# A decoder's causal attention written anew: scores once in fp32, score products of two steps alternating between the halves of the array's rows

**Profile.** The page is one execution under the profiler, slowest core; times in us unless marked ns, Lnnn a source line. Parts: engine busy times, 40 slices in busy tenths (PEclk is TensorE's granted clock), DMA queues, the critical chain, the costliest instruction groups (busy, mean ns, idle before and its releaser), DMA issues. The chain is left out here.

```text
span 2207.9 us, 44797 instructions
## 1 busy us (share of the span) xinstructions
PE 1499.2 (68%) x16948; PEld 1058.8 (48%) x16948; DVE 1416.3 (64%) x3287; ACT 877.3 (40%) x1764; POOL 930.9 (42%) x1096
## 2 busy tenths in 40 slices
PE   4799999999999568888853058830426777753280
PEld 1466666666666435555542047830314555543170
DVE  4688888888896458887865035434455766754354
ACT  2344444444444246666622023310215766741330
POOL 3656465474470312222244700047234665661506
PEclk9999999999999679998965579975757887875595
DMA  2000000000000101111043112222221111104422
GB/s 88 1 9 4 10 10 4 10 9 5 10 4 7 39 24 49 28 37 40 18 138 105 52 40 70 64 56 63 73 74 32 27 46 28 32 21 143 148 69 72
DMA packets 161303, 97.10 MB, mean 44 GB/s; under 512 B 53059, under 2 KB 147821, under 8 KB 160964
## 3 DMA queue, kind: packets, MB, share of 16 engines
q1 hardware_dynamic: 154948, 82.02, 13.2%
q0 software_dynamic: 6144, 12.22, 1.8%
HBM read 52.57 MB, written 33.55 MB: 39 GB/s over the span
## 5 line engine op out<-in xcount | busy, mean ns | idle before, releaser
L639 POOL TENSOR_TENSOR own_full<-own_rot 128x512 f32<-128x512 f32 x128 | 162.6, 1270 | 160.6 <-DVE own_rot L714 151.0
L1177 POOL DMA_INDIRECT mix_got<-results,mix_fetch x96 | 94.9, 988 | 280.6 <-DMA results<-mix_yo 253.3
L741 DVE TENSOR_REDUCE cross_negmax<-cross_scores 128x4 f32<-128x512 f32 x256 | 173.7, 679 | 34.5 <-PE cross_scores L449 34.1
L265 POOL TENSOR_TENSOR cross_pl<-cross_pf,cross_ph 128x512 f16<-128x512 f32 x128 | 147.6, 1155 | 89.7 <-ACT cross_pf L576 89.1
L575 ACT ACTIVATE cross_ph<-cross_scoresT 128x512 f16<-128x512 f32 x256 | 152.9, 597 | 65.5 <-PE cross_scoresT L491 56.9
L489 PE MATMUL cross_scoresT<-cross_qk,cross_kblock 128*128 128x128 f16 x1024 | 164.8, 240 | 0.0
L491 PE MATMUL cross_scoresT<-cross_maxT,cross_sel 128*128 128x128 bf16 x1024 | 164.7, 240 | 0.0
L631 POOL TENSOR_TENSOR own_qkl<-own_full,own_qkh 128x512 f16<-128x512 f32 x128 | 157.7, 1235 | 0.0
L576 ACT ACTIVATE cross_pf<-cross_scoresT 128x512 f32<-128x512 f32 x256 | 152.8, 597 | 0.0
L553 ACT CAST own_qkh<-own_full 128x512 f16<-128x512 f32 x128 | 79.1, 618 | 158.8 <-POOL own_full L639 156.9
L380 PE MATMUL cross_attended<-cross_vl,cross_ph 128*128 128x9 f16 x1024 | 104.8, 171 | 50.4 <-DVE cross_att L751 46.0
(11 more groups left out here) (332 smaller groups left out, 5812.3 us busy)
## 6 DMA issues: line engine op xcount, KB each, us to landing
mix_stage<-in_mix_w SPq DMA_DIRECT2D x48, 256.0 KB
cross_kblock<-cross_krows SPq DMA_DIRECT2D x64, 128.0 KB
slots<-mix_blank SPq DMA_DIRECT2D x14, 512.0 KB, 6.1
mix_xg<-slots SPq DMA_DIRECT2D x56, 128.0 KB
results<-mix_yo SPq DMA_DIRECT2D x56, 128.0 KB, 1.8
cross_xin<-after SPq DMA_DIRECT2D x16, 256.0 KB, 3.3
cross_cin<-in_ctx SPq DMA_DIRECT2D x16, 256.0 KB, 3.4
after<-cross_xout SPq DMA_DIRECT2D x64, 64.0 KB, 1.5
```

The source lines that it names most:

```text
L265: ops.tensor_tensor(pl[g][:], pf[g % 2][:], ph[g][:], ALU.subtract).then_inc(s_plow, 1)
L639: nc.gpsimd.tensor_tensor(full[g % 2][:], rot[g % 2][0][:], rot[g % 2][1][:], ALU.add)\
L741: nc.vector.tensor_reduce(negmax[bb % 2][:, HU * seat(g):HU * seat(g) + HU], scp[g % 2][:].rearrange("p (h t) -> p h t", h=HU), AX.X, ALU. ...
```

**Timings so far.**

- median of 3 runs: 2192.21 us (2181.61 to 2193.36)
- profiled execution, span from first to last instruction: 2207.9 us; the page gives no other time of it
- PE busy: 1499.2 us (68%)
- PEld busy: 1058.8 us (48%)
- DVE busy: 1416.3 us (64%)
- ACT busy: 877.3 us (40%)
- POOL busy: 930.9 us (42%)
- mean granted PE clock: 0.831 of full speed

**Task.**

```python
q, k, v = x @ wq.T + bq, x @ wk.T + bk, x @ wv.T + bv
q, k = _rope(q, k)         # x * cos + rotate(x) * sin; rotate: (-x2, x1) of neighbouring features
p = softmax(q @ k.T / sqrt(64) with later positions masked)
x1 = layernorm(x + (p @ v) @ wo.T + bo)
```

**Patch.** A new function `own_attention_pass` takes the place of the first call; cross-attention and all later passes are as before. What it does:

- Projections and values stay in three fp16 products; v, q, k, p and the attended values are kept in fp32, and scores, attend and output products are fp32.
- q and k are projected once. DVE multiplies a piece by sine (`crossed`) and cosine (`straight`), two DMAs copy odd partitions of `crossed` to even ones of `swapped` and the reverse, POOL adds. Three buffers each. 16 pieces in a quad, one a step, 20 steps ahead of the unit that is attended.
- Scores are computed once, with the mask first. At each even step PE issues the scores of two units: 2 causal products and 8 fp32 products over 64 rows, which go in turn to the lower half (first unit, bank 0) and the upper half (second unit, bank 1).
- ACT exponentiates each head's 128x128 with the maximum as bias and the sum beside it, DVE takes the reciprocal, POOL divides, PE turns four heads (`turn_p`), ACT copies them, and PE multiplies with the values, whose four products go in turn to the lower and the upper half of the output's partitions.
- The values of a quad are eight half rows through the one bank `msc`, which x's turn and the output product also use.

The core of the diff (its loops are, in this order, those of PE, ACT, POOL, DVE and SP; `FIRST` is -22, `LAST` 133, `AHEAD` 20, `NR` 3; `values` comes in every second step, `out` at step 4 row + 5; where t is -19 stands the bias product, which waits for v, the output weights and DVE's sums):

```diff
+            def scores(u):
+                n, b, g = u // 16, u // 4 % 4, u % 4
...
+                wait(pe, s_exp, u)
+                for i in range(2):
+                    nc.tensor.matmul(scp[i][:], identb[:], causal[:], start=True, stop=False, skip_group_check=True)
+                for j in range(HU):
+                    for i in range(2):
+                        r, c = place(g + i, j)
+                        mm = nc.tensor.matmul(scp[i][:, j * P:(j + 1) * P], qk[0][n % 2][r, c, b * S:(b + 1) * S],
+                                              qk[1][n % 2][r, c, b * S:(b + 1) * S], start=False, stop=True,
+                                              skip_group_check=True)
+                        if j == HU - 1:
+                            mm.then_inc(s_S, 1)
...
+            def attend(u):
...
+                for j in range(HU):
+                    h = 4 * g + j
+                    o = avp[64 * (j % 2):64 * (j % 2) + 64, (j // 2) * P:(j // 2 + 1) * P]
+                    mm = nc.tensor.matmul(o, v[n % 2][:, b, 64 * h:64 * h + 64], pt[u % 2][:, j * P:(j + 1) * P],
+                                          start=True, stop=True, skip_group_check=True)
...
+            for t in range(FIRST, LAST):
+                n, f, i, row = quad_at(t), t + AHEAD, v_at(t), row_at(t, 5)
+                if n is not None:
+                    turn_x(n, t)
+                if t % 2 == 0 and 0 <= t + 2 < NU:
+                    scores(t + 2)
+                if 0 <= f < NF:
+                    piece(f)
+                if 0 <= t < NU:
+                    turn_p(t)
+                if i is not None:
+                    values(i, t)
+                if t == -AHEAD + 1:
...
+                if 0 <= t - 1 < NU:
+                    attend(t - 1)
+                if row is not None:
+                    out(row, t)
...
+            for t in range(FIRST + 1, LAST):
...
+                if 0 <= t < NU:
+                    turned(t)
+                if 0 <= t + 2 < NU:
+                    exps(t + 2)
+                if i is not None:
+                    values(i)
+                if 0 <= t - 1 < NU:
+                    attended(t - 1)
...
+            for t in range(FIRST, LAST + 3):
...
+                if 0 <= t + 1 < NU:
+                    norm(t + 1)
+                if 0 <= f < NF:
+                    add(f)
...
+            for t in range(FIRST + 1, LAST + 4):
...
+                if 0 <= t + 1 < NU:
+                    reciprocal(t + 1)
+                if 0 <= t + 2 < NU:
+                    peak(t + 2)
+                if 0 <= t + AHEAD < NF:
+                    rotate(t + AHEAD)
...
+            for t in range(FIRST, LAST):
+                f = t + AHEAD
+                if 0 <= f < NF:
+                    i = f % NR
+                    sp.wait_ge(s_sin, f + 1)
+                    wait(sp, s_qk, f - NR + 1)
+                    sp.dma_start(swapped[i][0:P:2, :], crossed[i][1:P:2, :]).then_inc(s_swap[i], 16)
+                    sp.dma_start(swapped[i][1:P:2, :], crossed[i][0:P:2, :]).then_inc(s_swap[i], 16)
...
-    attention_pass(nc, "own", a["x"], x1, group("own_"), k | {"sel": k["sel_own"]}, scale=0.125)
+    own_attention_pass(nc, "own", a["x"], x1, group("own_"), k)
```

More of the change, by code:

```diff
@@ L1643, in constants @@
     sign = np.where(np.arange(dh) % 2 == 0, np.float32(-1), np.float32(1))
-    c["cos"] = np.ascontiguousarray(np.tile(np.cos(emb).T.astype(np.float32), (2, QUAD)))
-    c["sin"] = np.ascontiguousarray(np.tile((np.sin(emb) * sign).T.astype(np.float32), (2, QUAD)))
+    partner = np.arange(dh) ^ 1
+    for name, scale in (("q", np.float32(dh ** -0.5)), ("k", np.float32(1))):
+        c[f"cos{name}"] = np.ascontiguousarray(np.tile(np.cos(emb).T.astype(np.float32) * scale, (2, QUAD)))
+        c[f"sin{name}"] = np.ascontiguousarray(np.tile((np.sin(emb) * sign).T.astype(np.float32)[partner] * scale, (2, QUAD)))
     own = np.zeros((P, 2, HU, P), np.float32)
@@ L1690, in rows_cross @@
     return out
-def swap_pairs(t):
-    import numpy as np
-    return np.ascontiguousarray(t.reshape((-1, 2) + t.shape[1:])[:, ::-1].reshape(t.shape))
 def attention_layout(own, wq, bq, wk, bk, wv, bv, wo, bo):
@@ L1706, in attention_layout @@
          "vbias": np.ascontiguousarray(bv.reshape(no, P).T), "obias": bo}
[L1707 to L1710, removed]
+    r["bias"] = np.ascontiguousarray(np.stack([rows(bq), rows(bk)], axis=1))
     return r
```

327 lines of the change are left out of this document (added).

**Predicted.** The old pass was taken as bound by PE's work (95% busy, over at 756 us). New pass: opening 55, 54 pairs x 8.28 = 447, ten pairs 69, tail 12, ending at 583, 173 us less: 2019 us, range 1972 to 2085.

**Outcome.** Faster: a run takes 8.3% less time than it did.

The changed kernel takes 2013.36 us (median of four runs, 2011.16 to 2017.58), the kernel before 2188.62 beside it (2181.61 to 2193.36): a ratio of 0.9169 [0.9112, 0.9226], 175 us less. Forecast were 2019, in a range of 1972 to 2085. A second set, run later as a control, gave 2007.21 against 2198.98, 0.9116 [0.9082, 0.9149].

A forecast was written before the change was run, and what follows sets the result against it.

The forecast's parts named there:

- S: PE time of the eight score products of a pair of steps: 1.34 us taken, between 0.89 and 1.78.
- A: PE time of a step's four attend products, alternating between column halves: 0.67 us taken, between 0.45 and 0.89.
- the case of partial overlap: Products on the two halves overlap in part: 2019 us, range 2000 to 2040, chance 0.42.
- the case of full overlap: Products on the two halves run wholly side by side: 1981 us, range 1972 to 2000, chance 0.19.
- The upper end: No overlap between halves: score products 1.78 us a pair, attend products 0.89 us a step.
- the chain: A pair's round through PE and ACT, scores to next scores: 6.64 us plus score products, 7.98 us.
- The opening: Time to the first scores: third piece at 24.5 us, 16 more steps at 1.9 us, 55 us (50 to 61).
- the ring: Three swap buffers: 5.0 us plus landing for three pieces; in the opening 1.8 to 2.3 us a step, 1.9 taken.
- ACT's chain: ACT's part of a pair's round, two turned copies, exponentials, values and attended copies in queue order: 4.70 us.
- The first: Rival: alternation overlaps nothing and PE's queue sets every second pair: 2059 us; chance 0.28, shared with longer hops.
- The second: Rival: both halves overlap wholly, ACT's queue sets both pairs, more PE speed is worth nothing: 1981 us; chance 0.19.
- The third: Rival: slow swap, landing of 9 us, 9.3 us a pair: 2094 us; chance 0.06, shared with another ring.
- The fourth: Rival: PE waits for ACT in each pair, clock falls to 1.2 GHz: 2450 us in all; chance 0.03.

The follow-up runs named there:

- run 8: Kernel before the change, without the two low-part products of the turned scores: 2162.01 us, ratio 0.981.
- run 1: Changed kernel with the eight score products issued half by half, four lower then four upper, instead of alternating: 2061.89 us, 0.9367.
- run 12: Changed kernel with the output product in 16 narrow products, neighbours alternating between column halves: 2016.23 us, 0.9177.
- run 7: Changed kernel with ACT's exponentials ahead of its turned copy, DVE's maximum ahead of its reciprocal, and the values copy on DVE: 1968.49 us, 0.8942.
- run 4: Changed kernel without the two swap DMAs of a piece, so the rotation is not the reference's: 2001.65 us, 0.9104.
- run 6: Changed kernel with ACT's exponentials ahead of its turned copy and DVE's maximum ahead of its reciprocal: 1964.69 us, 0.8921.
- run 10: Changed kernel with only ACT's exponentials put ahead of its turned copy, DVE's order as it was: 1965.93 us, 0.8939.
- run 9: Changed kernel with the output product in 16 narrow products, eight on one column half, then eight on the other: 2049.55 us, 0.9323.
- run 11: On top of run 7's kernel, values products issued only in pairs without output, two in each: 1956.12 us, 0.8904.
- run 2: Changed kernel with each step's four attend products ordered 0, 2, 1, 3, by column halves instead of alternating: 2013.39 us, 0.9155.
- run 3: Changed kernel with the values copy moved from ACT's queue to DVE, behind the rotation: 1994.65 us, 0.9064.

**Why the prediction was right, and where it was not.**

**What bounded the kernel before** was read rightly: run 8 shows PE as the bound, for some 36 of the 57 us taken from it. DVE's 82% meant a second bound close behind, which mattered for no term here.

**S and A were mis-sized.** The forecast was the case of partial overlap, 1.34 and 0.67. Measured S is 1.00 and A 0.49 (303.48 to 304.07 less the change of 0.10), near the lower ends of 0.89 and 0.45: it was the case of full overlap, which had 0.19. The row that drew me to the middle, the fp32 weight loads of 192 ns, is there after the change too (a median of 188 ns), and the products overlap all the same. The upper end was too high as well: in run 1 the piece follows the scores after 1.64 us (303.51 to 305.15), so half by half S is 1.54, not 1.78, and the group's 1.71 us include the last pass's way out. By the Trainium skill's page TensorEngine Tiling (Key Properties) different tiles may load weights and multiply in parallel; the trace agrees, for the halves of the rows in run 1 and for those of the columns in run 12. The Trainium skill's page TensorE: Matmul & The Clock Gate (LDWEIGHTS) gives, as an estimate, 107 ns for a load of 128 columns; run 1 agrees with it for neighbours on one half, whose passes start 0.11 us apart (last section), and the alternating products, at 0.059, do not follow it.

**A term was missing.** In pairs with output PE's queue was summed as if it ran without a wait. It holds one, 0.50 us at the second attend, from ACT's queue. I had ACT's order in full for the chain, and did not ask of each item in it who on PE waits for that one. And the output product, taken at 8 x 0.22 = 1.78, lasts 1.88 (309.77 to 311.65 in the control; from 306.42 to 308.52 in the first trace the missing causal product is included).

**The two errors cancelled.** With the measured S and A the sum gives 6.64 + 1.00 = 7.64 for a pair without output, which is measured (7.62 to 7.70), and 5.64 + 1.00 + 0.98 = 7.62 for one with output. With the output's 0.10 that is 7.72, which run 7 measures, where the wait is gone; with the 0.50 it is 8.22, measured 8.28 (from start to start the wait costs 0.56, since the idle time is counted only from the end of the turns). The eighth pair's turn of x is 1.21 (9.49 against 8.28), put at 1.0. Mean: (4 x 7.64 + 3 x 8.28 + 9.49) / 8 = 8.11, against 8.28 forecast and 7.66 for full overlap. Right in the time, then, but by the wrong one of its cases, and by luck. Who had known S and A exactly would have forecast some 1988 from the same sum (55 + 54 x 7.77 + 65 + 12 = 552 for the pass), 25 us too low.

**The opening** was put at 55 us and took 46.2. The third piece came at 23.63 (24.5 forecast), but the 16 steps behind it took 22.6 us, 1.4 each, not 1.9. The landing (2.0 us) was in its bounds, and the ring as summed gives 1.9 a step with it; so its length, or charging all of it to each step, was the error. With no swap at all (run 4) the 16 steps still take 19.0 us (24.79 to 43.77), so the swap is worth some 0.2 us of a step. What paces the rest was not tried.

**The pass's end**: 570 against 583. Of the 13 us the opening makes 8.8; the 54 pairs make 7.1 (439.9 us from the first scores at 46.24 to the 55th at 486.11, 447 forecast); the last ten and the tail took 83.7 against 81.

**ACT's chain in the pairs without output** is shown by runs 6 and 10: a change of ACT's order alone takes 0.97 us out of such a pair. The chain's length of 4.70 was right (7.62 less 1.94 less 1.00 is 4.68), but it was a matter of order: the exponentials need not wait behind the turned copy, which waits for PE.

**The rivals.** The first is excluded by run 1 (1.71 us for the group where neighbours share a half, 48 us more). The second was right in S and A, but not in its time or in its reason: ACT's chain sets only the pairs without output, and work on PE still counts in the others (runs 9 and 11). The third is excluded by the landings and run 4. The fourth is excluded by the clock of 0.99 over the pass, though some single pairs do run at the lower level (below).

**What to carry to other kernels.**

Where two engines pass work back and forth, write both queues side by side and ask of each item who waits for it; a copy that stands behind four exponentials is a wait on the other engine even where neither is full. Put first in a queue what the longest path needs, not what came first in the step: exchanging two lines on ACT was worth 41 us here, about as much as the alternation on the array. And a forecast that meets the time proves nothing of its terms; only the rows of the trace, taken term by term, do.

**What the runs showed of the hardware.**

An fp32 product shows as two passes. On the mean passes of 64 rows start 0.096 us apart with four products in a row on one half of the rows and 0.059 apart alternating (run 1 and the changed kernel). Passes of 64 columns start 0.097 us apart with sixteen in a row on one column half and 0.054 apart alternating (runs 9 and 12), and with four in a row there is no such loss (0.056, run 2).

The single records of the traces, which the timeline's rows merge, show how. Where neighbours share a half, passes start 0.11 us apart. Where they alternate (the control's scores), two start 0.007 us apart and the next two 0.105 later: one of each half. And where the program goes from one half to the other, the first pass of the second half starts 0.005 us behind the fourth from last of the first half, ahead of the three that stand before it in the program (run 1, in each of the 39 score groups at full clock between 70 and 440 us; which pass is which is inferred from the one that signals the first half's end, the eleventh of the sixteen to start). Run 9's output fits, where overlap begins with the 13th of 16 passes, and so does run 2: with four passes to a half the second half starts beside the first at once, and the order written costs nothing. In the rows the alternating neighbours also lie in two PSUM banks, which no run separates from the halves; the columns' products all go to one bank and overlap too.

The granted clock falls now and then for some microseconds in the midst of steady work: between the third pair and the last ten in five pairs of run 1, in seven of run 12, in two each of the control and of run 9, in one of run 2, and in none of the first profile of the changed kernel or of runs 3, 4, 6, 7, 10 and 11. All of them are pairs with output, at whose start PE had just waited over 1 us for ACT. But most pairs with such a wait kept the full clock, and run 3, which waits longest (1.72 us in its row, some 1.5 without the missing causal product), had no fall there. A fall costs 1.1 to 3.7 us. What decides which pair it hits was not looked for; a difference of 10 us is not to be read from one profile here.
